# Six chained 3x3 convolutions: the staggered copy of level 2 moves from VectorE to DMA

## The chip, the cores and the metric

The kernel runs on all 8 cores of one Trainium2 chip, one image of the batch on each core, with no exchange between cores. The time is the device time of the slowest core, in microseconds (us). The kernel before takes 533.74 us (median of three runs, 533.33 to 534.74).

## The reference

Input `x` has 8 images of 16 channels and 512x512 pixels, float32. Three residual blocks follow each other, each of two 3x3 convolutions with 16 channels in and out, and then a bias that depends on the position alone is added:

```
for block in 0, 1, 2:
    y = conv3x3(x, w1) + b1
    y = relu(y)
    x = conv3x3(y, w2) + b2 + x
...
h = relu(nd[..., None] * W1[0] + b1)      # nd: a table over row - column
bias = einsum('qkm,mh->qkh', h, W2) + b2
return x + bias.transpose(2, 0, 1)
```

## The kernel before

**Levels and tiles.** The six convolutions are c = 0 to 5. Convolution c reads level c and writes level L = c + 1; level 0 is the input, level 6 the output. Every level is cut into 32 steps (k = 0 to 31). One step of one convolution is a job. For a job TensorE needs two tiles of 128 partitions by 2 x 514 floats: `near(L, k)`, which is the level as computed, and `far(L, k)`, the same rows staggered. Two quadrants (32 partitions each) of a far tile equal those of its own near tile, `near(L, k)`; the other two are those of the next one, `near(L, k + 1)`. So `far(L, k)` is complete only when step k + 1 of the level has been computed.

**How a far tile is made.** For level 2 VectorE computes the near tile (line 665: sums in PSUM + bias + the old level) and then copies the whole tile to `far` (line 678, `far_made`). One job of that level later, `hand_on` overwrites two quadrants of it from the next near tile: on GpSimd (line 440) two copies, or, in the first 15 jobs of the two shared convolutions and at the end (`shared_hand`), one on GpSimd and one on ScalarE (line 550). Both wait for `far_made` and for the next near tile. Each copy adds 16 to `next_in`, and `next_done` waits for 32 per tile. Level 4 is copied by ScalarE (line 583), levels 1, 3 and 5 are written twice by ScalarE from the sums.

**Shared convolutions.** Convolutions 2 and 4 (`SHARED`) also use the sum of the two column parities of both tiles. VectorE makes `near_sums` (line 688), GpSimd `far_sums` (`complete_sums`, line 430), for which GpSimd first waits until the far tile is complete (`next_done`). The result goes from PSUM through ScalarE (line 521), VectorE (line 636) and ScalarE again (lines 531 and 540).

**Order.** Every engine walks the same list of 192 jobs, `JOBS`, made of three strings of convolution numbers:

```
FILL = "000011012210321003210432104321054321054321054321045321"
DRAIN = "453214532154232534345345445555"
PERIOD = "054321"
```

Each engine works strictly in this order, so an instruction that waits holds up all that stands behind it on its engine. That holds for SyncE's queue (SP) too, which issues nearly all transfers: the loads of the input (`load_near` line 255, `load_far` line 258), the weights (line 261), the table `large` (line 310), the first near tile of each level kept in HBM (`keep`, lines 278 to 283), which completes the last far tile (`complete_last`, line 269), and the stores (line 324). At the start, jobs (c, k) follow as (0,0) (0,1) (0,2) (0,3) (1,0) (1,1) (0,4) (1,2) (2,0) (2,1) (1,3) (0,5) (3,0) (2,2), so the first two far tiles of level 2 are used by the ninth and the tenth job.

Of the kernel before, what the change touches and what calls it, by code (L numbers as in the profile page):

```python
# [42 lines left out]
TURNED = (0, 0, 1, 1, 0, 0, 1)  # L43
NEAR = (4, 3, 3, 4, 4, 3)
FAR = (5, 3, 4, 4, 5, 2)
# [4 lines left out]
REDUCE = True  # L50

ACT_FAR = (4,)


FILL = "000011012210321003210432104321054321054321054321045321"
# [50 lines left out]
def conv_kernel(nc, x, weights, small, large, out):  # L106
    with ExitStack() as ctx:  # L107
# [41 lines left out]
        conv_done = [sem(f"conv_done{c}") for c in range(CONVS)]  # L149
        near_made = [None] + [sem(f"near_made{L}") for L in range(1, CONVS + 1)]  # L150
        far_made = [None] + [sem(f"far_made{L}") for L in range(1, CONVS)]
        next_in = [None] + [[sem(f"next_in{L}_{i}") for i in range(FAR[L])] for L in range(1, CONVS)]
# [15 lines left out]
        def quad(q):  # L168
            return slice(Q * q, Q * (q + 1))

        def near(L, k):
            if L == 5 and k >= SPARE:
                return nears[1][:, k - SPARE, :, :]
            return nears[L][:, k % NEAR[L], :, :]

        def far(L, k):
            if L == 5 and k >= SPARE:
                return fars[1][:, k - SPARE, :, :]
            return fars[L][:, k % FAR[L], :, :]
# [29 lines left out]
        def quads_in(L, k):  # L209
            if L == 5 and k >= SPARE:  # L210
                return spare_in[k - SPARE]
            return next_in[L][k % FAR[L]]

        def next_done(L, k):

            if L == 5 and k >= SPARE:
                return spare_in[k - SPARE], 32
            return next_in[L][k % FAR[L]], 32 * (k // FAR[L] + 1)

        shared = ps[:, 2 * SUMS:2 * SUMS + 2, 0:PLANE]  # L220

# [24 lines left out]
        def wait_far_free(engine, L, k):  # L246
            if L == 5 and k >= SPARE:
                engine.wait_ge(conv_done[1], STEPS)
            elif k >= FAR[L]:
                engine.wait_ge(conv_done[L], k - FAR[L] + 1)  # L250

        @block.sync
        def _(sp):
            def load_near(k):
                sp.dma_start(near(0, k), x[k, 0]).then_inc(x_near_in[k % NEAR[0]], 16)

            def load_far(k):
                sp.dma_start(far(0, k), x[k, 1]).then_inc(x_far_in[k % FAR[0]], 16)

            def load_weights(c):  # L260
                sp.dma_start(w_sb[c][:, 0:3, :, :, :], weights[:, c]).then_inc(weights_in[c], 16)

            def complete_last(L):

                k = STEPS - 1
                sp.wait_ge(far_made[L], k + 1)
                sp.wait_ge(kept_in[L], 48 if L % 2 else 64)
                for i, q in enumerate((quad(TURNED[L]), quad(2 + TURNED[L]))):
                    sp.dma_start(far(L, k)[q, :, :], kept[L][i]).then_inc(quads_in(L, k), 16)

            def keep(L):

                src, dst = near(L, 0), kept[L]
                low, high = quad(TURNED[L]), quad(2 + TURNED[L])
                sp.wait_ge(near_made[L], 1)
                if L % 2 == 0:
                    for i, (q, other) in enumerate(((low, high), (high, low))):
                        sp.dma_start(dst[i, :, 0, :], src[q, 1, :]).then_inc(kept_in[L], 16)
                        sp.dma_start(dst[i, :, 1, :], src[other, 0, :]).then_inc(kept_in[L], 16)
                else:  # L280
                    sp.dma_start(dst[0], src[high, :, :]).then_inc(kept_in[L], 16)
                    sp.dma_start(dst[1, :, 0, :], src[low, 1, :]).then_inc(kept_in[L], 16)
                    sp.dma_start(dst[1, :, 1, :], src[low, 0, :]).then_inc(kept_in[L], 16)

            for part in range(SPLIT):
                for k in range(2):
                    cols = first_columns(part)
                    sp.dma_start(near(0, k)[:, :, cols], x[k, 0, :, :, cols]).then_inc(x_first_in[part], 16)
            sp.dma_start(small_sb[:, :], small).then_inc(small_in, 16)
            for k in range(2, COPIED + 1):  # L290
                load_near(k)
            load_far(COPIED)
            load_weights(1)
            for k in range(COPIED + 1, NEAR[0]):
                load_near(k)
            load_far(COPIED + 1)
            load_weights(2)
            sp.wait_ge(padded, 1)
            for c, k in JOBS:
                L = c + 1  # L300
                if c == 0 and k + NEAR[0] < STEPS:
                    sp.wait_ge(conv_done[0], k + 1)
                    load_near(k + NEAR[0])

                if c == 0 and COPIED + 2 + k < FAR[0]:
                    load_far(COPIED + 2 + k)
                if c == 1 and k < 1:
                    load_weights(3)
                elif c == 1 and k == 1:
                    sp.dma_start(large_sb[:, :], large).then_inc(large_in, 16)  # L310
                elif c == 1 and 2 <= k < 4:
                    load_weights(k + 2)
                if L < CONVS and k == 0:
                    keep(L)
                if c == 1 and k + FAR[0] < STEPS:

                    sp.wait_ge(conv_done[0], k + 1)
                    sp.wait_ge(near_made[2], k + 1)
                    load_far(k + FAR[0])
                if L < CONVS and k == STEPS - 1:  # L320
                    complete_last(L)
                if L == CONVS and k < STEPS - 1:
                    sp.wait_ge(near_made[L], k + 1)
                    sp.dma_start(out[k], far(4, k)).then_inc(out_stored[k % FAR[4]], 16)
            for part in range(0, PARTS, 2):
                store_last(sp, part)
            for i in range(FAR[4]):
                sp.wait_ge(out_stored[i], 16 * ((STEPS - 2 - i) // FAR[4] + 1))
            sp.wait_ge(last_stored, 16 * PARTS)
# [96 lines left out]
        def _(pool):  # L426
# [4 lines left out]

            def hand_on(L, k, sums_before):

                pool.wait_ge(far_made[L], k + 1)
                pool.wait_ge(near_made[L], k + 2)
                if sums_before is not None:

                    pool.wait_ge(*sums_before)
                for q in (quad(TURNED[L]), quad(2 + TURNED[L]))[:1 if shared_hand(TURN[L - 1, k + 1]) else 2]:
                    nc.gpsimd.tensor_copy(out=far(L, k)[q, :, :], in_=near(L, k + 1)[q, :, :]).then_inc(  # L440
                        quads_in(L, k), 16)
# [33 lines left out]
            for c, k in JOBS:  # L475
                L = c + 1
# [11 lines left out]
        def _(act):  # L488
# [55 lines left out]

            def hand_on(L, k):

                act.wait_ge(far_made[L], k + 1)
                act.wait_ge(near_made[L], k + 2)
                q = quad(2 + TURNED[L])
                nc.scalar.activation(far(L, k)[q, :, :], near(L, k + 1)[q, :, :], ACT.Copy).then_inc(quads_in(L, k), 16)  # L550
# [21 lines left out]
            for j, (c, k) in enumerate(JOBS):  # L572
                if c % 2 == 0:
                    relu_level(j, c, k)
                if c + 1 in ACT_FAR:
                    L = c + 1
# [22 lines left out]
        def _(dve):  # L599
# [39 lines left out]
            def residual_level(j, c, k):  # L639
# [6 lines left out]
                if L < CONVS:  # L646
                    if k >= NEAR[L]:
                        dve.wait_ge(conv_done[L], k - NEAR[L] + 1)

                        dve.wait_ge(far_made[L], k - NEAR[L] + 1)  # L650
                    if k == NEAR[L]:
                        dve.wait_ge(kept_in[L], 64)
                else:

                    dve.wait_ge(conv_done[4], k + 1)
# [11 lines left out]
                            in1=old[:, strip, :, at], op0=ALU.add, op1=ALU.add)  # L667
                    made.then_inc(near_made[L], 1)
                if L < CONVS:
                    if k >= FAR[L]:  # L670

                        dve.wait_ge(conv_done[L], k - FAR[L] + 1)
                        dve.wait_ge(near_made[L + 2], k - FAR[L] + 1)
                        if L == 4:
                            dve.wait_ge(out_stored[k % FAR[4]], 16 * (k // FAR[4]))
                    dve.wait_ge(near_made[L], k + 1)
                    if L not in ACT_FAR:
                        nc.vector.tensor_copy(out=far(L, k)[:, :, 0:WIDTH - 1],  # L678
                                              in_=near(L, k)[:, :, 0:WIDTH - 1]).then_inc(far_made[L], 1)
                    if L in SHARED:  # L680
                        if k >= NEAR_SUMS[L]:
                            dve.wait_ge(conv_done[L], k - NEAR_SUMS[L] + 1)
                        both = by_parity(L, near(L, k))
                        sum_pairs(near_sums[L][:, k % NEAR_SUMS[L], :, :], both).then_inc(near_sums_made[L], 1)
# [128 lines left out]
```

## Time and profile before

| what | value |
|---|---|
| median of three runs | 533.74 us |
| span of the profiled execution, slowest core (core 6) | 535.7 us |
| spans of the eight cores in it | 530.5 to 535.7 us |
| TensorE matmul busy | 514.0 us, 96% |
| GpSimd busy | 396.3 us, 74% |
| ScalarE busy | 364.3 us, 68% |
| VectorE busy | 345.4 us, 64% |
| moved by DMA | 54.99 MB |

The span runs from the first to the last instruction on the slowest core. The profiled execution's own time is this 535.7 us; it lies 2.0 us above the median of the runs shown. The trace is of core 6 unless a row says otherwise.

### The profile page before, as it was taken

The numbers are of one execution on the slowest core, as the hardware profiler recorded it, in microseconds if no ns is written. First come the engines' busy times: TensorE is split into PE (matmuls) and PEld (weight loads), VectorE is DVE, ScalarE is ACT, GpSimd is POOL, SyncE is SP. The second block draws the span as 40 slices with busy tenths as digits, with TensorE's granted clock in tenths as the row PEclk, the third lists the DMA queues.
The fourth block names the chain that finished last, engine by engine and source line by source line (L and its number), as shares of the span: only waits on it lengthen the run. The fifth ranks groups of instructions, "written<-read, shape, count | busy, mean of one in ns | idle before, by whom it ended". The sixth has DMA issues, their size and how long they took to land. (4 is left out here: it accounts for less than half of the span.)

```text
span 535.7 us, 26314 instructions; the slowest of 8 cores (530.5 to 535.7 us)
## 1 busy us (share of the span) xinstructions
PE 514.0 (96%) x11920; PEld 305.7 (57%) x11920; DVE 345.4 (64%) x374; ACT 364.3 (68%) x434; POOL 396.3 (74%) x380
## 2 busy tenths in 40 slices
PE   6989999999999999999999999999999999998792
PEld 1445554444445555566666667677766677774531
DVE  3286767667766666666766667676666777765432
ACT  2768776767676676676667767766676666777660
POOL 2253697989887888988788788887888988877530
PEclk9999999999999999999999999999999999999887
DMA  8885432332322333323223332322221101210225
GB/s 233 209 233 164 129 101 82 120 122 98 104 90 76 120 122 120 120 83 103 79 105 120 122 120 87 115 83 84 82 82 43 52 14 43 101 56 10 101 82 98
DMA packets 16863, 54.99 MB, mean 103 GB/s; under 512 B 2192, under 2 KB 3984, under 8 KB 16752
## 3 DMA queue, kind: packets, MB, share of 16 engines
q1 hardware_dynamic: 16080, 52.85, 30.0%
q8 instruction: 94, 1.54, 1.2%
q10 hardware_dynamic: 672, 0.46, 0.8%
q14 instruction: 17, 0.14, 0.1%
HBM read 35.15 MB, written 18.16 MB: 99 GB/s over the span
## 5 line engine op out<-in xcount | busy, mean ns | idle before, releaser
L403 PE MATMUL ps<-near,w 64*32 64x256 f32 (+1 forms) x5144 | 471.7, 506 | 8.3 <-issue 4.2
L403 PE MATMUL ps<-far,w 64*32 64x256 f32 (+1 forms) x5144 | 469.4, 506 | 2.3 <-POOL far L440 1.2
L440 POOL COPY far<-near 32x1028 f32<-32x1028 f32 x299 | 320.9, 1073 | 98.5 <-ACT near L531 60.4
L403 PEld LDWEIGHTS ps<-near,w 64*32 64x32 f32 x5144 | 229.8, 107 | 101.4 <-issue 76.3
L403 PEld LDWEIGHTS ps<-far,w 64*32 64x32 f32 x5144 | 219.1, 106 | 96.8 <-issue 71.9
L531 ACT ACTIVATE near<-near 128x1024 f32<-128x1024 f32 x64 | 67.8, 1059 | 99.0 <-DVE near L636 99.0
L665 DVE SCALAR_TENSOR_TENSOR near<-ps,small_sb,far 128x512 f32<-128x512 f32 x128 | 93.2, 774 | 52.3 <-PE ps L403 51.8
L636 DVE TENSOR_TENSOR near<-ps,shared_sb 128x1024 f32<-128x1024 f32 x64 | 84.2, 1315 | 53.0 <-ACT shared_sb L521 30.5
L688 DVE TENSOR_REDUCE near_sums<-near 128x512 f32<-128x1024 f32 x64 | 80.0, 1250 | 7.3 <-DVE near L665 6.0
L665 DVE SCALAR_TENSOR_TENSOR far<-ps,final_bias,far 128x512 f32<-128x512 f32 (+1 forms) x66 | 45.4, 730 | 56.6 <-PE ps L403 56.6
L430 POOL TENSOR_TENSOR far_sums<-far 128x512 f32<-128x512 f32 x64 | 70.4, 1101 | 11.7 <-DMA far<-kept 1.5
L540 ACT ACTIVATE far<-near 128x1024 f32<-128x1024 f32 x64 | 67.8, 1059 | 2.7 <-PE ps L403 0.7
L510 ACT ACTIVATE hidden<-large_sb,small_sb 128x512 f32<-128x512 f32 (+56 forms) x116 | 66.5, 649 | 0.0
L521 ACT ACTIVATE shared_sb<-ps,small_sb 128x512 f32<-128x512 f32 x64 | 43.3, 677 | 10.7 <-PE ps L403 10.6
L536 ACT ACTIVATE near<-ps,small_sb 128x1024 f32<-128x1024 f32 x32 | 35.7, 1114 | 15.4 <-PE ps L403 13.8
L403 PE MATMUL ps<-near_sums,w 64*32 64x256 f32 x512 | 44.6, 383 | 0.0
L403 PE MATMUL ps<-far_sums,w 64*32 64x256 f32 x512 | 44.2, 384 | 0.1
L583 ACT ACTIVATE far<-near 128x1026 f32<-128x1026 f32 x32 | 33.9, 1058 | 15.3 <-DVE near L665 13.6
L678 DVE COPY far<-near 128x1026 f32<-128x1026 f32 x32 | 35.8, 1118 | 3.8
L542 ACT ACTIVATE far<-ps,small_sb 128x1024 f32<-128x1024 f32 x32 | 35.4, 1107 | 0.0
L337 PE MATMUL ps<-hidden,large_sb 64*32 64x512 f32 x464 | 34.1, 603 | 0.0
L403 PEld LDWEIGHTS ps<-near_sums,w 64*32 64x32 f32 x512 | 23.3, 108 | 3.1 <-issue 0.3
(36 smaller groups left out, 85.8 us busy)
## 6 DMA issues: line engine op xcount, KB each, us to landing
near<-x SPq DMA_DIRECT2D x32, 514.0 KB, 5.2
out<-far SPq DMA_DIRECT2D x31, 514.0 KB, 3.7
far<-x SPq DMA_DIRECT2D x29, 514.0 KB, 3.8
far<-kept SPq DMA_DIRECT2D x10, 128.5 KB, 2.4
w<-weights SPq DMA_DIRECT2D x5, 192.0 KB, 8.8
kept<-near SPq DMA_DIRECT2D x14, 64.2 KB, 2.8
large_sb<-large SPq DMA_DIRECT2D x1, 527.0 KB, 7.2
kept<-near SPq DMA_DIRECT2D x3, 128.5 KB, 2.5
```

The source lines that it names most:

```text
L403: mm = pe.matmul(tile, w_sb[c][half(h), i, t, cut, :], src[half(h), f // 2, first:first + count], start=start and L < CONVS, stop=stop)
L430: return nc.gpsimd.tensor_tensor(to, both[:, :, 0, :], both[:, :, 1, :], ALU.add)
L440: nc.gpsimd.tensor_copy(out=far(L, k)[q, :, :], in_=near(L, k + 1)[q, :, :]).then_inc(quads_in(L, k), 16)
L510: made = nc.scalar.activation(rows(k)[:, f, 0:width], dist_sb[:, at:at + width], ACT.Relu, bias=b1, scale=row_sb[:, which:which + 1])
L521: nc.scalar.activation(shared_sb[:, n % 2, :, :], shared, ACT.Identity, bias=bias_sb[:, c:c + 1]).then_inc(shared_read, 1)
L531: nc.scalar.activation(to, to, ACT.Relu).then_inc(near_made[L], 1)
L536: nc.scalar.activation(to, sums(j), ACT.Relu, bias=bias_sb[:, c:c + 1]).then_inc(near_made[L], 1)
L540: nc.scalar.activation(far(L, k)[:, :, 1:COLS + 1], to, ACT.Copy).then_inc(far_made[L], 1)
L636: nc.vector.tensor_tensor(by_parity(L, near(L, k)), sums_by_parity(j, c), both, ALU.add).then_inc(added[c], 1)
L665: made = nc.vector.scalar_tensor_tensor(out=to[:, strip, :, at], in0=sums_by_parity(j + part, c)[:, strip, :, at], scalar=bias, in1=old[:, ...
L678: nc.vector.tensor_copy(out=far(L, k)[:, :, 0:WIDTH - 1], in_=near(L, k)[:, :, 0:WIDTH - 1]).then_inc(far_made[L], 1)
L688: return nc.vector.tensor_reduce(to, src.rearrange("p s o n -> p s n o"), mybir.AxisListType.X, ALU.add)
```

## The change

Level 2 gets a list of its own, `DMA_FAR`. Its full copy on VectorE is gone. In its place SyncE issues two transfers of 32 partitions each (`copy_far`), from `near(2, k)` to the two quadrants of `far(2, k)` that its own near tile fills. They wait for the near tile and for the slot of the far tile to be free. `hand_on` for level 2 no longer waits for `far_made`: it writes the other two quadrants as soon as the slot is free and the next near tile is made (`wait_far_begun`). The two transfers count on the same semaphore as GpSimd's two copies, so `next_done` now waits for 64 per tile: TensorE and `far_sums` wait for the transfers with it. Before a near tile of level 2 is written again, VectorE waits for the convolution that read it, and no longer for `far_made`.

```diff
+DMA_FAR = (2,)
...
-            return next_in[L][k % FAR[L]], 32 * (k // FAR[L] + 1)
+            return next_in[L][k % FAR[L]], (64 if L in DMA_FAR else 32) * (k // FAR[L] + 1)
...
                 engine.wait_ge(conv_done[L], k - FAR[L] + 1)
+                if L in DMA_FAR:
+                    engine.wait_ge(near_made[L + 2], k - FAR[L] + 1)
+
+        def wait_far_begun(engine, L, k):
+
+            if L in DMA_FAR:
+                wait_far_free(engine, L, k)
+            else:
+                engine.wait_ge(far_made[L], k + 1)
...
+            def copy_far(L, k):
+
+                sp.wait_ge(near_made[L], k + 1)
+                wait_far_free(sp, L, k)
+                for q in (quad(1 - TURNED[L]), quad(3 - TURNED[L])):
+                    sp.dma_start(far(L, k)[q, :, :], near(L, k)[q, :, :]).then_inc(quads_in(L, k), 16)
...
                     load_far(k + FAR[0])
+                if L in DMA_FAR:
+                    copy_far(L, k)
...
             def hand_on(L, k, sums_before):
 
-                pool.wait_ge(far_made[L], k + 1)
+                wait_far_begun(pool, L, k)
                 pool.wait_ge(near_made[L], k + 2)
...
-
-                        dve.wait_ge(far_made[L], k - NEAR[L] + 1)
+                        if L not in DMA_FAR:
+                            dve.wait_ge(far_made[L], k - NEAR[L] + 1)
...
-                    if L not in ACT_FAR:
+                    if L not in ACT_FAR and L not in DMA_FAR:
```

On SyncE's queue, this is the place of jobs (1,0), (1,1) and (1,2) before: the four pieces of `keep(2)`, a load of `far(0, 5)`, the table, and the loads behind it.

```order
L278 DMA kept<-near 32x514 [waits near_made2]
L279 DMA kept<-near 32x514
L278 DMA kept<-near 32x514
L279 DMA kept<-near 32x514
L258 DMA far<-x 128x1028 [waits near_made2,conv_done0]
L310 DMA large_sb<-large 128x1054
L258 DMA far<-x 128x1028 [waits near_made2,conv_done0]
L255 DMA near<-x 128x1028 [waits conv_done0]
L261 DMA w<-weights 128x384
L258 DMA far<-x 128x1028 [waits near_made2,conv_done0]
```

The same place after the change (line 301 is `copy_far`):

```order
L289 DMA kept<-near 32x514 [waits near_made2]
L290 DMA kept<-near 32x514
L289 DMA kept<-near 32x514
L290 DMA kept<-near 32x514
L269 DMA far<-x 128x1028 [waits near_made2,conv_done0]
L301 DMA far<-near 32x1028 [waits near_made2]
L301 DMA far<-near 32x1028
L328 DMA large_sb<-large 128x1054
L269 DMA far<-x 128x1028 [waits near_made2,conv_done0]
L301 DMA far<-near 32x1028 [waits near_made2]
L301 DMA far<-near 32x1028
L266 DMA near<-x 128x1028 [waits conv_done0]
L272 DMA w<-weights 128x384
```

Each pair of copies stands behind a load of an input tile of 514 KB, and the second pair also behind the table of 527 KB.

On VectorE, jobs (1,0) and (1,1) before, with the copy between the near tile and its sums:

```order
L665 SCALAR_TENSOR_TENSOR near<-ps,small_sb,far 128x2x256 [waits conv_done1,x_first_copied0,final_bias_made,padded]
L665 SCALAR_TENSOR_TENSOR near<-ps,small_sb,far 128x2x256
L678 COPY far<-near 128x2x513 [waits near_made2]
L688 TENSOR_REDUCE near_sums<-near 128x512
L625 TENSOR_TENSOR w<-w 128x128 [waits weights_in2]
L626 TENSOR_TENSOR w<-w 128x128
L665 SCALAR_TENSOR_TENSOR near<-ps,small_sb,far 128x2x256 [waits x_far_in1,conv_done1]
```

And after:

```order
L685 SCALAR_TENSOR_TENSOR near<-ps,small_sb,far 128x2x256 [waits conv_done1,x_first_copied0,final_bias_made,padded]
L685 SCALAR_TENSOR_TENSOR near<-ps,small_sb,far 128x2x256
L707 TENSOR_REDUCE near_sums<-near 128x512 [waits near_made2]
L645 TENSOR_TENSOR w<-w 128x128 [waits weights_in2]
L646 TENSOR_TENSOR w<-w 128x128
L685 SCALAR_TENSOR_TENSOR near<-ps,small_sb,far 128x2x256 [waits x_far_in1,conv_done1]
```

The copy is gone, and what stood behind it moves up by one instruction.

## Rows read from the trace of the kernel before

**Rows 1.** Slices of the page: TensorE busy, granted clock, DMA share.

```profile
PE   6989999999999999999999999999999999998792
...
PEclk9999999999999999999999999999999999999887
DMA  8885432332322333323223332322221101210225
```

**Rows 2.** Windows: us, busy of each engine, granted clock, DMA share, GB/s.

```profile
0.00:96.40 96.40, 89.29 (x1824) 42.75 (x1832) 59.19 (x71) 66.79 (x70) 52.09 (x60) 0.96 0.56 160
96.40:463.90 367.50, 367.50 (x8762) 229.21 (x8754) 253.21 (x266) 256.05 (x311) 309.11 (x288) 1.00 0.27 93
463.90:535.70 71.80, 57.22 (x1352) 33.79 (x1336) 32.98 (x39) 41.43 (x54) 35.12 (x34) 0.91 0.26 76
```

**Rows 3.** Groups of the page: VectorE's full copy and GpSimd's quadrant copies.

```profile
L440 POOL COPY far<-near 32x1028 f32<-32x1028 f32 x299 | 320.9, 1073 | 98.5 <-ACT near L531 60.4
...
L678 DVE COPY far<-near 128x1026 f32<-128x1026 f32 x32 | 35.8, 1118 | 3.8
```

**Rows 4.** Timeline of VectorE at the first near tiles of level 2.

```profile
26.17 1.69 DVE L665 SCALAR_TENSOR_TENSOR near<-ps,small_sb,far 128x512 f32<-128x512 f32 x2 [10.61 <-PE ps L403]
27.90 1.01 DVE L678 COPY far<-near 128x1026 f32<-128x1026 f32 x1
...
30.38 1.41 DVE L665 SCALAR_TENSOR_TENSOR near<-ps,small_sb,far 128x512 f32<-128x512 f32 x2
31.82 0.69 DVE L678 COPY far<-near 128x1026 f32<-128x1026 f32 x1
```

**Rows 5.** Timeline of SyncE's queue there: start of issue, its length.

```profile
29.68 0.43 SPq L279 DMA_DIRECT2D kept<-near  x1
30.20 0.37 SPq L258 DMA_DIRECT2D far<-x  x1
30.61 0.46 SPq L310 DMA_DIRECT2D large_sb<-large  x1
31.86 0.33 SPq L258 DMA_DIRECT2D far<-x  x1
```

**Rows 6.** The loads issued at 30.20 and at 31.86: KB, us to landing.

```profile
far<-x SPq DMA_DIRECT2D x1, 514.0 KB, 5.4
```
```profile
far<-x SPq DMA_DIRECT2D x1, 514.0 KB, 7.8
```

**Rows 7.** DMA issues of the page: transfers of a quadrant's size in a quiet stretch.

```profile
far<-kept SPq DMA_DIRECT2D x10, 128.5 KB, 2.4
```

**Rows 8.** Timeline of TensorE: jobs (2,0) and (2,1), then (1,3).

```profile
33.48 0.38 PE L403 MATMUL ps<-near,w 64*32 64x256 f32 x1
...
35.60 0.61 PE L403 MATMUL ps<-far,w 64*32 64x256 f32 x8
38.24 0.45 PE L403 MATMUL ps<-near,w 64*32 64x256 f32 x4 [2.03 <-ACT shared_sb L521]
...
42.08 0.64 PE L403 MATMUL ps<-near,w 64*32 64x512 f32 x4
```

**Rows 9.** Windows around jobs (2,0) and (2,1), columns as in rows 2.

```profile
33.40:38.20 4.80, 2.81 (x88) 1.55 (x76) 4.12 (x6) 4.51 (x5) 4.29 (x5) 1.00 0.94 302
38.20:42.10 3.90, 3.86 (x81) 2.99 (x89) 1.11 (x1) 2.69 (x3) 0.34 (x1) 0.56 0.94 315
```

**Rows 10.** Core 7: issue and landing of its far(0, 6), then TensorE.

```profile
32.79 0.38 SPq L258 DMA_DIRECT2D far<-x  x1
```
```profile
far<-x SPq DMA_DIRECT2D x1, 514.0 KB, 10.3
```
```profile
43.55 0.60 PE L403 MATMUL ps<-near,w 64*32 64x512 f32 x3
```

**Rows 11.** Timeline of GpSimd: two copies, then far_sums and two more.

```profile
31.95 1.47 POOL L440 COPY far<-near 32x1028 f32<-32x1028 f32 x1 [3.59 <-DVE near L665]
...
44.95 1.03 POOL L440 COPY far<-near 32x1028 f32<-32x1028 f32 x1 [6.41 <-ACT near L531]
```

**Rows 12.** TensorE's wait in job (3,3) of the fill.

```profile
86.52 0.63 PE L403 MATMUL ps<-far,w 64*32 64x512 f32 x4 [0.58 <-POOL far L440]
```

**Rows 13.** GpSimd, four copies and two sums, and VectorE's copy beside them.

```profile
461.97 4.69 POOL L440 COPY far<-near 32x1028 f32<-32x1028 f32 x4 [0.87 <-ACT near L531]
466.80 2.15 POOL L430 TENSOR_TENSOR far_sums<-far 128x512 f32<-128x512 f32 x2
```
```profile
462.49 1.07 DVE L678 COPY far<-near 128x1026 f32<-128x1026 f32 x1
```

More of the change, by code:

```diff
@@ L265, in complete_last @@
                 k = STEPS - 1
-                sp.wait_ge(far_made[L], k + 1)
+                wait_far_begun(sp, L, k)
                 sp.wait_ge(kept_in[L], 48 if L % 2 else 64)
@@ L545, in hand_on @@
             def hand_on(L, k):
-                act.wait_ge(far_made[L], k + 1)
+                wait_far_begun(act, L, k)
                 act.wait_ge(near_made[L], k + 2)
@@ L669, in residual_level @@
                 if L < CONVS:
[L670 to L675, printed above, removed]
-                    dve.wait_ge(near_made[L], k + 1)
-                    if L not in ACT_FAR:
+                    dve.wait_ge(near_made[L], k + 1)
+                    if L not in ACT_FAR and L not in DMA_FAR:
+                        if k >= FAR[L]:
+                            dve.wait_ge(conv_done[L], k - FAR[L] + 1)
+                            dve.wait_ge(near_made[L + 2], k - FAR[L] + 1)
+                            if L == 4:
+                                dve.wait_ge(out_stored[k % FAR[4]], 16 * (k // FAR[4]))
                         nc.vector.tensor_copy(out=far(L, k)[:, :, 0:WIDTH - 1],
```

## The prediction, on record before the changed kernel ran

> **What bounds the kernel now.** I read the page's slices first. TensorE shows nine tenths or more in all slices but the first few and the last four, and the granted clock dips only at the end [rows 1]. Windows then give the shape in three parts: a fill of 96.4 us in which TensorE is busy for 89.3, a middle of 367.5 us in which it is busy for all 367.5 at a granted clock of 1.00, and a drain of 71.8 us with 57.2 busy [rows 2]. In the middle nobody else's time counts: VectorE works 253 of the 367.5 us, GpSimd 309. A change can only move the time if it makes TensorE wait there, or if it changes the waits of the fill and of the drain. Everything that TensorE loses in the fill is kept to the end, since the middle has no idle time in which to catch up.
>
> **The change in the middle.** It removes 32 copies of 1118 ns on VectorE, 35.8 us of its work [rows 3]. They lie beside TensorE's work, so all but the two or three at the ends are worth nothing by themselves. It adds 64 transfers of 128.5 KB. The page has transfers of this size with a landing after 2.4 us [rows 7]. In the repeating part a far tile of level 2 is not complete before the next near tile, one period of six jobs later (the middle holds 142 jobs, the 32nd to the 173rd, so six take 15.5 us). A landing after 2.4 us, or after 7.8 [rows 6], is hidden by that period. SyncE spends about 0.43 us on each issue [rows 5], 0.9 us per period, in a queue that mostly waits; the load of an input tile behind it is issued 0.9 us later and has buffers of four and five tiles ahead of it. The new waits in front of the pair (`conv_done[2]` and `near_made[4]` of four steps earlier) belong to jobs that come before (1,k) in the list, so nothing is held up behind them. DMA engines are busy for 0.27 of the middle [rows 2], and 8.4 MB more on 54.99 would add a few hundredths. I cost the middle at 0; if its cover were gone, it would be the landing minus 15.5 us per period, and no row comes near that.
>
> **The change in the fill.** Here the cover is thin. The first two far tiles of level 2 are read by the ninth and the tenth job, each four jobs after its near tile. Step by step on core 6:
>
> The first near tile is made at 27.86 (26.17 + 1.69) [rows 4]. SyncE then issues the four kept pieces, until 30.11, and the load of far(0,5) at 30.20 [rows 5]. The new pair goes out behind it, at about 30.6 and 31.0, and the table and the load of far(0,6) slip by 0.9 us. That load landed 5.4 us after its issue, at 35.6 [rows 6]: the transfers in front are still on their way. Job (2,0) begins at 33.48 [rows 8]. So the first pair lands at 33.4 at best (31.0 plus the quiet 2.4 us [rows 7]), and, behind the load at 35.6 plus its own 263 KB at 302 GB/s [rows 9], 0.9 us: 36.5. I take the later end, since large and small transfers of this stretch share one queue and a DMA share of 0.94 leaves no free engine [rows 9].
>
> That would cost 3 us if TensorE had no wait of its own behind it. It has: after (2,0) it waits 2.03 us for ScalarE's read of the shared sums, until 38.24 [rows 8]. With the pair at 36.5, GpSimd makes the sums of (2,0) until 37.7, the read ends about 1 us later than before, and (2,1) could begin at 39.2: 1.0 us lost.
>
> The second pair is what ends last. It is issued behind the table and behind far(0,6), which landed at 31.86 + 7.8 = 39.7 [rows 5, 6]. Four pieces, 526 KB, now lie in front of or beside it; at 302 to 315 GB/s [rows 9] they take 1.7 us. So the second pair lands at about 41.4, and job (2,1), which began at 38.24, can start its far half only then. At a granted clock of 0.56 that job took 3.84 us, until 42.08 [rows 8, 9], which is 2.15 at full clock. It would end at 43.5 at full clock or at 45.2 at the low one: **1.5 to 3.1 us later on core 6**. On core 7 the same load landed at 32.79 + 10.3 = 43.1, and the next job began at 43.55 [rows 10]; 43.1 + 1.7 + 2.15 is 46.95, **3.4 us later**. Core 7's span is 535.5 us, only 0.2 under core 6, so the slowest core would be later by about 3.2. The later tiles of level 2 are safe: between near tile (1,2) and job (2,2) stand five jobs, over 12 us.
>
> The other end of this cost is nothing: if the pieces passed the loads and took 2.4 us from issue, the second pair (issued about 33.3) would land at 35.7, before 38.24.
>
> **What the change gives back.** GpSimd's copy of a quadrant took 1.47 us when VectorE's copy ran beside it (31.82 to 32.51), and 1.03 where none did [rows 4, 11]: 0.4 us. Over the kernel the mean of 1073 ns [rows 3] against 1.03 says about 13 us of GpSimd's time in all. The Trainium skill (SBUF — State Buffer, section Who interferes with whom) says that a VectorE copy in its two-port mode and a GpSimd instruction exclude each other: the second waits until the first is done. The rows agree, and by that rule too the loss ends with the copy. It pays only where TensorE waits for GpSimd. I find two such places. In job (3,3) TensorE waits 0.58 us for GpSimd's copy [rows 12], behind a copy of VectorE that begins beside it: 0.4 us of gain. In the drain four copies take 4.69 us with VectorE's last copy beside them, where four at 1.03 are 4.1 and the gaps between them, and the sums of (2,30) stand behind them [rows 13], for which I take TensorE to wait: again 0.4. VectorE itself is 1.0 us earlier with the second near tile (30.38 was late by the copy at 27.90 [rows 4]), but the tile's user now waits for the DMA. Sum of the gains: 0.8 us; below, nothing, if the next wait (ScalarE's) takes their place.
>
> **Sum.** Plus 3.2, minus 0.8, gives 2.4 us at full clock. TensorE would stand idle for some 5 us in the stretch from 33.5 to 41.4 instead of 2.0, and core 6 already shows the clock at 0.56 behind such a wait [rows 9]. A core that meets it pays up to 1.7 us more. I add 0.5 for it: 2.9 us, 0.5%. The profiled span of 535.7 becomes 538.6; it stood 2.0 above the median of 533.74, so I forecast 536.6.
>
> **Rivals.** *The delay is hidden or absorbed* (no change). For it: in quiet a quadrant lands in 2.4 us [rows 7], and DMA engines need not be late alike. The Trainium skill (DMA: Bandwidth & Descriptors, section Queues, rings and completion order) says that each DMA engine takes its descriptors in ring order and that completion is not FIFO for the issuing engine. The first half of the rule gives the late landing, the second would allow it to shrink a little. Against it: the loads issued at 31.86 took 7.8 us where 5.4 were needed a moment before [rows 6]. If both pairs landed by their own time only, the sum would be -0.8 us, 532.9; if only one half of the delay stays, +0.9, 534.6.
>
> *Faster.* GpSimd, free of VectorE's copy, could be earlier by 0.4 us in each of the five or six periods of the fill and in three of the drain, if its copies ended the waits there each time, while both pairs land in time. That would be about 3 us: 530.7. It decides from the point where the second pair lands before 38.2. Against it: GpSimd mostly waits for ScalarE's near tile, 60.4 of its 98.5 us of idle time [rows 3], and only the one wait in rows 12 shows TensorE behind its copy in the fill.
>
> *Deeper.* The pair of (2,1) lands late and the low clock lies over the work behind it on every core; 3.4 plus 1.7 on core 7 minus 0.8 gives 4.3, 538.0, and with more loads delayed 540.
>
> **How the numbers follow.** A measurement of this kernel can tell about 0.3%, 1.6 us. Late landing with its ordinary price 0.52, with the deeper price 0.18, both slower: 0.70. Hidden or absorbed 0.23, faster 0.07. The likeliest case alone runs from 535.4 to 539. The range from 533.6 to 539.8 leaves out most of the faster case and the far end of the deeper one.
>
> **What would show it.** In the trace after: 64 rows of far<-near on SyncE's queue; the second pair landing after 40 us; TensorE waiting for a DMA or for GpSimd's sums in jobs (2,0) and (2,1), which should show idle time of over 4 us between 33 and 42; the fill's end (first job of convolution 5) at about 99 to 100 instead of 96.4; the middle still 100% busy with the same 367.5 us; GpSimd's mean copy near 1035 ns. The prediction is wrong if the pairs land within 3 us of their issue, if the middle gets idle time, or if the drain changes by more than the 0.4 us that I gave it.

## The result, and the profile after

The changed kernel takes 538.31 us (median of four runs, 536.58 to 538.68) against 533.54 us (four runs of the kernel before, 533.25 to 534.74). The ratio is 1.008, 95% interval 1.0059 to 1.0101: slower, by 4.3 us as the ratio has it and by 4.8 as the medians do. The forecast was 536.6 us, 2.9 us slower, in a range of 533.6 to 539.8.

The slices of the page after, as in [rows 1], show the same kernel: TensorE busy nearly everywhere, a clock dip in the fill and a thin end.

```profile
PE   7979999999999999999999999999999999998883
...
PEclk9998999999999999999999999999999999999998
DMA  8786653532344443333444333344331222211224
```

The windows of core 7, the slowest, divided as in [rows 2]: fill to the first job of convolution 5, middle, drain.

```profile
0.00:99.90 99.90, 91.46 (x1824) 44.25 (x1832) 51.66 (x64) 66.62 (x70) 49.61 (x60) 0.95 0.63 173
99.90:468.30 368.40, 368.40 (x8762) 265.01 (x8754) 227.35 (x241) 256.28 (x312) 300.49 (x288) 1.00 0.37 110
468.30:536.80 68.50, 54.33 (x1352) 33.76 (x1336) 32.58 (x38) 41.45 (x54) 34.79 (x34) 0.97 0.28 83
```

The fill ends at 99.9, where it ended at 96.4 on core 6 before [rows 2] and at 97.9 on core 7. The middle has TensorE busy for all of its 368.4 us, and VectorE works 227 us there instead of 253. The last row looks better than before, and so the spans compare more kindly (536.8 against 535.7) than the times. Most of that is this one execution's own: its clock at the end was 0.97 and not 0.91, and two experiments below whose drain is this kernel's to the instruction (the copies issued early, and the second tile by VectorE) took 69.8 and 69.4 us from job (4,26) to the end (mean of the cores), like the kernel before with 69.6, where this execution took 67.6. Six more profiles with the same drain took 68.2 to 69.0, so the drain varies by over 1.5 us between executions. The profiled execution of before also lay above its median. So the comparison goes by stretches, read from TensorE's instructions, the first matmul of a job to the first matmul of another, as a mean over the eight cores. "Again" is a second profile on another chip. In some executions, whatever the kernel, the cores of a die run longer at a lower granted clock; such executions are left out of every ratio and such cores of every mean, so that after again is a mean over six.

| us, mean of the cores | (2,0) to (2,1) | (2,1) to (1,3) | (1,3) to (3,0) | (3,0) to (2,2) | (2,2) to (0,6) | (2,0) to (0,6) |
|---|---|---|---|---|---|---|
| before | 4.8 | 3.1 | 5.3 | 3.0 | 5.1 | 21.3 |
| before again | 4.8 | 2.9 | 5.3 | 2.9 | 5.1 | 21.1 |
| after | 6.4 | 5.1 | 5.5 | 2.8 | 5.2 | 25.0 |
| after again | 6.1 | 5.3 | 5.6 | 2.7 | 5.1 | 24.9 |

Jobs (2,0) and (2,1) hold the loss: 1.3 to 1.6 us up to the start of (2,1) and 2.0 to 2.4 us within it. From (0,6) to the first job of convolution 5 the change gives 0.2 to 0.3 us back (41.6 and 41.5 before, 41.4 and 41.2 after).

Both jobs together, from the start of (2,0) to that of (1,3), divide into idle time and busy time of TensorE. The last column is an estimate from the records of each core: the busy time times the share of the clock that was not granted in it.

| us, mean of the cores, (2,0) to (1,3) | in all | idle | busy | of the busy time, lost to the low clock |
|---|---|---|---|---|
| before | 7.9 | 2.4 | 5.4 | 0.3 |
| before again | 7.7 | 2.1 | 5.7 | 0.6 |
| after | 11.5 | 4.3 | 7.2 | 1.9 |
| after again | 11.4 | 4.2 | 7.2 | 1.7 |

Of the 3.7 us that the two jobs lose, about 2.0 are idle time and about 1.3 are the low clock. Before, the clock fell in them on two of the eight cores, and on three in the second profile. After, it fell on every core of both means, and cost each of the first profile's eight cores 1.2 to 2.9 us.

SyncE's queue on core 7 around the first two pairs, as in [rows 5]: start of issue, its length, line, what is copied.

```profile
29.45 0.37 SPq L269 DMA_DIRECT2D far<-x  x1
29.86 1.24 SPq L301 DMA_DIRECT2D far<-near  x2
31.14 0.57 SPq L328 DMA_DIRECT2D large_sb<-large  x1
31.81 0.46 SPq L269 DMA_DIRECT2D far<-x  x1
32.31 1.29 SPq L301 DMA_DIRECT2D far<-near  x2
```

What the two pairs took from issue to landing (KB, then the median of two in us):

```profile
far<-near SPq DMA_DIRECT2D x2, 128.5 KB, 5.9
```
```profile
far<-near SPq DMA_DIRECT2D x2, 128.5 KB, 8.2
```

The second copy of the first pair landed at 36.67, that of the second at 41.84. TensorE's timeline on core 7 follows each by 0.05 us, and then shows the end of (2,1):

```profile
36.72 0.42 PE L423 MATMUL ps<-far,w 64*32 64x256 f32 x4 [2.92 <-DMA far<-near]
...
41.89 0.65 PE L423 MATMUL ps<-far,w 64*32 64x256 f32 x4 [1.03 <-DMA far<-near]
...
45.21 0.60 PE L423 MATMUL ps<-near,w 64*32 64x512 f32 x4
```

Such a row names in brackets the idle time before it and what ended it. In the first row four matmuls take 0.42 us, in the second 0.65: the lower clock. The windows of the stretch (columns as in rows 2, the third from the end is the granted clock, the second the DMA share):

```profile
33.20:36.70 3.50, 0.59 (x16) 0.11 (x4) 1.41 (x2) 2.63 (x3) 0.00 (x0) 1.00 0.98 284
36.70:39.80 3.10, 2.94 (x71) 1.62 (x76) 0.00 (x0) 0.69 (x1) 2.78 (x3) 0.75 1.04 315
39.80:45.20 5.40, 4.37 (x80) 1.96 (x80) 2.36 (x2) 2.15 (x3) 1.48 (x2) 0.51 0.89 266
45.20:58.10 12.90, 12.90 (x288) 7.64 (x280) 9.58 (x17) 10.74 (x12) 4.19 (x4) 1.00 0.57 155
```

TensorE works 0.59 of 3.50 us while the first pair is on its way, and then does (2,1) at a clock of 0.51, close to the lower of its two levels (1.2 of 2.4 GHz); from 45.2 on it is never idle again in this stretch. The DMA engines are full until then (0.89 to 1.04) and about half busy behind it (0.57). In the groups of the page, GpSimd's copies, as in [rows 3], its sums with what their waits come from, and the 64 new transfers:

```profile
L460 POOL COPY far<-near 32x1028 f32<-32x1028 f32 x299 | 310.0, 1037 | 107.0 <-ACT near L551 70.2
...
L450 POOL TENSOR_TENSOR far_sums<-far 128x512 f32<-128x512 f32 x64 | 70.1, 1096 | 18.6 <-DMA far<-near 7.0
...
far<-near SPq DMA_DIRECT2D x64, 128.5 KB, 4.6
```

The list of waits of core 7 over the whole kernel (us in total, times, longest) has each of these DMA waits just twice, at the first two tiles. On the other cores it is the same, so the other 30 pairs were waited for by nobody:

```profile
POOL far_sums L450 <- DMA far<-near: 7.0, 2, 5.2
...
PE ps L423 <- DMA far<-near: 4.0, 2, 2.9
```

### The profile page after: what moved, and what is told of

Its sections match the earlier page's. It is cut to its first block and busy times, and to the rows that moved or that the text cites. A ratio compares the mean times of both kernels' runs of the same rounds, so it can differ in the third digit from the quotient of the medians.

```text
span 536.8 us, 26318 instructions; the slowest of 8 cores (530.9 to 536.8 us)
## 1 busy us (share of the span) xinstructions
PE 514.2 (96%) x11920; PEld 343.0 (64%) x11920; DVE 311.6 (58%) x342; ACT 364.4 (68%) x434; POOL 384.9 (72%) x380
## 5 line engine op out<-in xcount | busy, mean ns | idle before, releaser
L460 POOL COPY far<-near 32x1028 f32<-32x1028 f32 x299 | 310.0, 1037 | 107.0 <-ACT near L551 70.2
L423 PEld LDWEIGHTS ps<-near,w 64*32 64x32 f32 x5144 | 232.4, 107 | 79.4 <-issue 25.4
L656 DVE TENSOR_TENSOR near<-ps,shared_sb 128x1024 f32<-128x1024 f32 x64 | 83.1, 1299 | 61.6 <-ACT shared_sb L541 43.0
L423 PE MATMUL ps<-near_sums,w 64*32 64x256 f32 x512 | 45.8, 379 | 0.0
L423 PE MATMUL ps<-far_sums,w 64*32 64x256 f32 x512 | 45.2, 382 | 0.1
L357 PE MATMUL ps<-hidden,large_sb 64*32 64x512 f32 x464 | 35.8, 589 | 1.1 <-ACT hidden L530 1.1
L357 PEld LDWEIGHTS ps<-hidden,large_sb 64*32 64x32 f32 x464 | 15.5, 106 | 8.7 <-issue 2.5
## 6 DMA issues: line engine op xcount, KB each, us to landing
far<-near SPq DMA_DIRECT2D x64, 128.5 KB, 4.6
far<-kept SPq DMA_DIRECT2D x10, 128.5 KB, 2.5
```

The lines of the kernel that those rows point to most:

```text
L357: mm = pe.matmul(to[quad(f), h, at:at + count], w2[half(h), :], rows(k)[half(h), f, at:at + count], start=True, stop=False)
L423: mm = pe.matmul(tile, w_sb[c][half(h), i, t, cut, :], src[half(h), f // 2, first:first + count], start=start and L < CONVS, stop=stop)
L656: nc.vector.tensor_tensor(by_parity(L, near(L, k)), sums_by_parity(j, c), both, ALU.add).then_inc(added[c], 1)
```

## The experiments

Theory A: the whole loss is the late landing of the first two pairs. Theory B: the other 30 pairs cost something too (traffic, time on SyncE's queue). Theory C, which came up for the remedy: it is the place in the queue, or the bandwidth, that makes them late. All kernels are edits of the changed kernel unless said otherwise. The expectations speak of the stretch from (2,0) to (0,6), which takes 21.3 us before (21.1 again, 21.2 on the mean) and 25.0 after (24.9 again).

**The first two tiles by VectorE again.** The 30 other pairs stay DMA. `by_dma(L, k)` takes the place of `L in DMA_FAR` in the copies and their waits.

```diff
+def by_dma(L, k):
+    return L in DMA_FAR and k >= 2
```

> The changed kernel, but far tiles 0 and 1 of level 2 are copied by VectorE as before; the 30 later ones by DMA. Theory A (the price is the late landing of the pairs of tiles 0 and 1, behind the loads of the fill; nothing else costs): the whole loss of 4.8 us goes and GpSimd's freedom in job (3,3) stays, so 532.9 to 533.7 us, ratio to the kernel before 0.999 to 1.000. Theory B (a part of the loss is the extra traffic and the issues of the other 30 pairs, which show as short waits in the middle): 534.5 to 537, ratio 1.002 to 1.006.

The ratio was 0.9978 (0.9946 to 1.001), the stretch 21.6 us. No core waits for a transfer of level 2. The 30 pairs, 7.9 MB and 60 issues, cost nothing that can be seen, and the first two tiles hold all of the loss: A stands, B falls.

**The first two pairs at the head of their jobs.** SyncE issues them before the weights, the kept pieces and the loads.

```diff
+                if L in DMA_FAR and k < 2:
+                    copy_far(L, k)
...
-                if L in DMA_FAR:
+                if L in DMA_FAR and k >= 2:
                     copy_far(L, k)
```

> The changed kernel, with the pairs of tiles 0 and 1 issued first in their job: ahead of the weights, the kept pieces and the load of the input tile. Theory A, order in the queue: pair 0 lands about 3 us after its near tile, before TensorE wants it; pair 1 stays behind one load (far(0,5)) but is ahead of the table and of far(0,6), so it lands near 36.5 instead of 41.8, and the loss is gone: 533 to 534 us, ratio 0.999 to 1.001. Rival C (the stretch is short of bandwidth as a whole, and the order in the queue matters little): TensorE's waits for the pairs remain, 536 to 538 us.

The ratio was 1.0016 (0.9981 to 1.0051), the stretch 22.7 us, so between the two expectations. On core 7 the first pair now landed 2.7 us after its issue, nearly as in quiet (2.4 to 4.4 us over the eight cores), and nobody waited for it. The second, behind the load of far(0,5), still took 5.0 and 6.7 us there. TensorE's timeline on core 0: the first row is (2,1) beginning behind ScalarE, as in [rows 8], the second its wait for the pair.

```profile
36.84 0.64 PE L425 MATMUL ps<-near,w 64*32 64x256 f32 x8 [1.52 <-ACT shared_sb L543]
...
39.86 0.65 PE L425 MATMUL ps<-far,w 64*32 64x256 f32 x4 [2.39 <-DMA far<-near]
```

Up to (2,1) nothing is lost: (2,0) takes 4.0 us, 0.8 less than before. Within (2,1) the second pair costs 1.5 us (4.5 against 3.0), where it was 2.0 to 2.4. A further 0.9 us goes behind (2,2): on four cores TensorE stood idle for 0.3 to 2.0 us around job (1,4), and the trace names no cause. An earlier place heals the first pair and about a third of the second.

**The first two pairs on ScalarE's queue.** ScalarE issues them itself at jobs (1,0) and (1,1), and SyncE the others.

```diff
-                if L in DMA_FAR:
+                if L in DMA_FAR and k >= 2:
                     copy_far(L, k)
...
+                if c + 1 in DMA_FAR and k < 2:
+                    L = c + 1
+                    act.wait_ge(near_made[L], k + 1)
+                    for q in (quad(1 - TURNED[L]), quad(3 - TURNED[L])):
+                        act.dma_start(far(L, k)[q, :, :], near(L, k)[q, :, :]).then_inc(quads_in(L, k), 16)
```

> The changed kernel, with the pairs of tiles 0 and 1 issued by ScalarE, on its own queue, right after their near tiles; the later ones by SyncE. Theory A (the pairs wait behind the loads of SyncE's queue, not for bandwidth): they land 2.5 to 4 us after issue, before 36, and the time is 533 to 534.5 us. Rival C (bandwidth): they land 5 us or more after issue, and 535 to 538 us. ScalarE's issues cost at most 1 us of its own time, where it waits anyhow.

The ratio was 1.0014 (0.9971 to 1.0057), the stretch 21.7 us. The first pair, with nothing ahead of it, took 2.5 to 4.7 us over the eight cores, much as it did when issued early on SyncE's queue. No load stands before the second pair in this queue either, and still it took 6.8 and 8.7 us on core 7 (5.4 to 8.5 on the others). On core 0 the median of the second pair's two copies was 6.9:

```profile
far<-near ACTq DMA_DIRECT2D x2, 128.5 KB, 6.9
```

What healed most of the fill is that both pairs set out earlier, by 2.9 and 2.3 us as measured from the start of (2,0), since the kept pieces, the loads and the table no longer stand ahead. By the issuing queue alone (theory C's one half) the second pair should have landed like transfers in quiet; it did not, beside a DMA share of 0.97 on core 0 (28 to 37 us) and 0.87 on core 7 (30 to 40 us). The Trainium skill (DMA: Bandwidth & Descriptors, section Issuing engines are not separate DMA queues) says that transfers started by several engines run on the same DMA engines and that a second issuer saves only time of issue. The trace agrees: the second pair started earlier and landed no faster (5.4 to 8.7 us from this queue, 4.4 to 7.1 when issued early on SyncE's).

The price is on ScalarE. (2,0) to (2,1) took 4.9 us, where the early pairs took 4.0: on core 0 TensorE waited 2.40 us for ScalarE's read of the shared sums, and 1.52 there. That the issues themselves make this read late is likely, but no run parts them from ScalarE's other work.

**No copy at all.** Level 2's own two quadrants are neither copied by VectorE nor by DMA; this kernel leaves out that work. At the start GpSimd zeroes the whole far buffer of level 2, and not only its edges.

```diff
-            return next_in[L][k % FAR[L]], (64 if L in DMA_FAR else 32) * (k // FAR[L] + 1)
+            return next_in[L][k % FAR[L]], 32 * (k // FAR[L] + 1)
...
-                if L in DMA_FAR:
-                    copy_far(L, k)
```

> Leaves out work: the two quadrants of each far tile of level 2 that come from its own near tile are never filled (zeros at first, then whatever stands there), neither by VectorE nor by DMA; GpSimd's part and all other work are as in the changed kernel. It gives what the removal of VectorE's copy is worth by itself. Theory A: 0.4 to 0.8 us under the kernel before, 532.7 to 533.1 us, and the changed kernel is 5.2 to 5.6 us above this one, all of it between 31 and 46 us of the fill. Rival D (VectorE's copy was a cover for nothing, and its removal alone already moves the time up, by clock or otherwise): 534 or more.

The ratio was 0.9963 (0.9927 to 0.9999), the stretch 20.6 us, from (0,6) to the first job of convolution 5 41.3 us instead of 41.6. So taking VectorE's copy away brings about 0.6 us at the first tiles and 0.3 behind them, if nothing has to take its place. GpSimd's shorter copies are in it. This is no hard bound: the last experiment below reached 20.3 us, and here TensorE stood idle around (2,1) and (1,3) on four cores for 0.3 to 2.0 us without a cause that the trace names.

**Both kernels again.** On one further chip, to see what a stretch and a total vary by.

> The kernel before, unchanged, for a second profile of it on the chip of the following runs. Theory A: from the start of job (2,0) to that of (0,6) about 21.3 us on the mean of the cores, the middle (jobs (5,0) to (4,26)) 367.5 to 367.9 on each core. If the short waits of the middle that the changed kernel shows (up to 2 us on one core) appear here too, they do not belong to the change.

> The changed kernel, unchanged, on the chip of the following runs: the stretch from (2,0) to (0,6) at 25.0 us again, the ratio to the kernel before 1.005 to 1.010.

Before again: ratio 1.0012 (0.9981 to 1.0044). After again: 1.0073 (1.0043 to 1.0102), with a mean span of the cores of 535.6 us against 531.9. Both are in the tables above. The second profile of before also answers a question on the middle: it took 367.5 to 370.4 us on its eight cores, as after did (367.5 to 369.4); the expectation of 367.5 to 367.9 missed. A window of its middle on core 1 shows TensorE busy for 363.71 of 364.40 us, in the kernel without any of these DMAs:

```profile
95.60:460.00 364.40, 363.71 (x8652) 275.67 (x8644) 246.14 (x260) 252.18 (x306) 304.04 (x283) 1.00 0.29 93
```

The 0.9 us by which core 7's middle is longer than [rows 2] can't be put down to the change.

**The first pair alone.** Tile 0 and tiles from 2 on by DMA, tile 1 by VectorE.

```diff
+    return L in DMA_FAR and k != 1
```

> The changed kernel, but far tile 1 of level 2 is copied by VectorE as before; tile 0 and all from 2 on by DMA. Theory A as predicted (the second pair ends last and carries most of the price): the stretch from (2,0) to (0,6) takes 22 to 23 us instead of 25.0, and the ratio to the kernel before falls to 1.001 to 1.003. Rival E (the first pair alone sets the time, since (2,0), its sums and ScalarE's read stand in a row behind it): 24 to 25 us, ratio 1.004 to 1.008.

A miss: the stretch took 23.8 us, between the two cases, and the ratio of 1.0072 (1.0039 to 1.0106) is the one of rival E. The first pair alone costs most of the loss. By jobs: (2,0) to (2,1) 6.1 us, 1.3 over before; (2,1) 2.9, nothing; (3,0) to (2,2) 3.9, 0.9 over. The last of these I had not seen. TensorE on core 0:

```profile
34.13 0.42 PE L428 MATMUL ps<-far,w 64*32 64x256 f32 x4 [2.19 <-DMA far<-near]
...
37.06 0.64 PE L428 MATMUL ps<-near,w 64*32 64x256 f32 x8 [0.19 <-issue]
```

The 2.0 us for ScalarE before (2,1) do shrink, here to 0.2, as the forecast had it. But (2,0) and (2,1) also make the first two near tiles of level 3, and job (3,0) reads both, since two quadrants of its far tile come from the second. TensorE meets a wait for ScalarE's copy of one of them inside (3,0). Before, on core 0:

```profile
45.09 0.63 PE L403 MATMUL ps<-far,w 64*32 64x512 f32 x4 [0.17 <-ACT far L550]
```

With the first pair alone, on core 0:

```profile
46.89 0.63 PE L428 MATMUL ps<-far,w 64*32 64x512 f32 x4 [0.48 <-ACT far L575]
```

The chain behind this copy begins with VectorE's addition for (2,0): ScalarE makes the first near tile from it, then its far tile, then reads the shared sums of (2,1), and makes the second near tile, its far tile and the copy, in this order in one queue. On VectorE an instruction stands in front of the addition. Before, on core 0, it ran ahead of the late step (`near_sums` of the third near tile, L688, then the addition for (2,0), L636):

```profile
34.60 1.22 DVE L688 TENSOR_REDUCE near_sums<-near 128x512 f32<-128x1024 f32 x1
...
36.36 1.23 DVE L636 TENSOR_TENSOR near<-ps,shared_sb 128x1024 f32<-128x1024 f32 x1 [0.54 <-ACT shared_sb L521]
```

With the first pair alone, on core 0, `near_sums` (L712) waits for the convolution that reads the buffer it writes, which is the late (2,0), and the addition (L661) waits behind it:

```profile
37.01 1.24 DVE L712 TENSOR_REDUCE near_sums<-near 128x512 f32<-128x1024 f32 x1 [3.96 <-PE ps L428]
38.17 1.22 DVE L661 TENSOR_TENSOR near<-ps,shared_sb 128x1024 f32<-128x1024 f32 x1
```

The addition begins 1.8 us later (38.17 against 36.36), and 1.8 us later TensorE gets the copy in (3,0) (46.89 against 45.09). ScalarE's read for (2,0) was only 0.5 us later (36.08 against 35.57). So the 1.2 us of `near_sums`, which were hidden, come to lie between (2,0) and its tile. This is read from the traces; no experiment moved `near_sums` alone. Where (2,1) itself is slow, TensorE comes later to (3,0) and finds the copy made: before, (3,0) took 3.5 to 3.6 us on the three cores that did (2,1) in 2.2 us, and 2.6 us on the other five.

**The table one job later.** The table and the weights behind it leave the place between the two pairs.

```diff
-                elif c == 1 and k == 1:
+                elif c == 1 and k == 2:
...
-                elif c == 1 and 2 <= k < 4:
-                    load_weights(k + 2)
+                elif c == 1 and 3 <= k < 5:
+                    load_weights(k + 1)
```

> The changed kernel, with the table of 527 KB (and the weights behind it) issued one job of convolution 1 later, behind the pair of tile 1 and not ahead of it. Theory A: the second pair lands about 2 us earlier, near 39.8, and the stretch from (2,0) to (0,6) takes 23 to 23.7 us instead of 25.0, the time 1.3 to 2 us less than the changed kernel's. Rival E (the first pair alone sets the time): the stretch stays above 24.5 us.

Ratio 1.0072 (1.0041 to 1.0104), stretch 23.9 us, between the expectations. (2,1) took 3.2 us instead of 5.1: without 527 KB ahead of it the second pair is in time on seven cores, and TensorE waits for it on one. But (3,0) to (2,2) took 3.8, as with the first pair alone, and the stretch got only 1.0 to 1.1 us shorter, which the ratios (1.0073 for the changed kernel on this chip) don't resolve. As soon as the second pair's delay goes, the first pair's second price shows behind it.

**The second pair alone, not the first.** Tile 0 by VectorE, the others by DMA.

```diff
+    return L in DMA_FAR and k >= 1
```

> The changed kernel, but far tile 0 of level 2 is copied by VectorE as before; tile 1 and all later ones by DMA: the reverse of the run with the first pair alone, whose stretch from (2,0) to (0,6) took 23.8 us against 21.1 before and 25.0 with both. If the two pairs' prices stand in a row, this one takes 25.0 - 23.8 + 21.1 = 22.3 us. If they overlap (the one that lands last sets the time, whichever it is), it takes 23 to 24.5 us.

Ratio 1.0088 (1.0062 to 1.0114), stretch 24.4 us. TensorE on core 0, where the copies had a median landing of 6.6 us:

```profile
36.49 0.64 PE L428 MATMUL ps<-near,w 64*32 64x256 f32 x8 [2.46 <-ACT shared_sb L546]
...
38.38 0.65 PE L428 MATMUL ps<-far,w 64*32 64x256 f32 x4 [1.25 <-DMA far<-near]
```

Here the full 2.46 us for ScalarE come first and the wait for the DMA on top, with the low clock over (2,1) on every core: (2,1) took 6.2 us, 3.2 over before, of which the clock takes 1.8 by the estimate above, while (3,0) to (2,2) was 2.6. With the first pair alone the clock fell in the two jobs on two of eight cores. By the stretch, the first pair alone costs 2.6 us (23.8 less 21.2), the second alone 3.2 and both 3.8. They overlap and do not add, as the expectation's second case had it.

**The first tile by GpSimd, the second by VectorE.** A version meant to beat both: GpSimd, idle then, copies the two quadrants of tile 0.

```diff
+    return L in DMA_FAR and k != 1
...
-                if L in DMA_FAR:
+                if by_dma(L, k) and k > 0:
                     copy_far(L, k)
...
+                if L in DMA_FAR and k == 0:
+                    pool.wait_ge(near_made[L], 1)
+                    for q in (quad(1 - TURNED[L]), quad(3 - TURNED[L])):
+                        nc.gpsimd.tensor_copy(out=far(L, 0)[q, :, :], in_=near(L, 0)[q, :, :]).then_inc(quads_in(L, 0), 16)
```

> Far tile 0 of level 2 gets its own two quadrants from GpSimd, which stands idle there for 3.6 us, tile 1 from VectorE as before, all later tiles by DMA. No transfer is waited for in the fill and one of VectorE's two early copies is gone. Theory A: the stretch from (2,0) to (0,6) takes 20.7 to 21.3 us, the fill behind it 41.2, the time 0 to 1.4 us under the kernel before (the run with no copy at all, 1.4 us under it on the mean of the cores, is the bound): ratio 0.997 to 1.000. Rival: GpSimd's two copies push its later ones back and TensorE waits for them, stretch 22 us or more.

The stretch was 20.3 us, 0.9 under before and a little under the expectation, and no core waits for a transfer. On core 0 the wait for ScalarE is 1.57 us where it was 2.02:

```profile
38.03 0.42 PE L428 MATMUL ps<-near,w 64*32 64x256 f32 x4 [1.57 <-ACT shared_sb L550]
```

The mean core was 0.6 us shorter than before on that chip, but the ratio is 1.001 (0.9992 to 1.0027): the best version of the change is not distinguishable from the kernel before.

The stretches of all the experiments by job, as in the first table above:

| us, mean of eight cores | (2,0) to (2,1) | (2,1) to (1,3) | (1,3) to (3,0) | (3,0) to (2,2) | (2,2) to (0,6) | (2,0) to (0,6) |
|---|---|---|---|---|---|---|
| first two tiles by VectorE | 4.8 | 2.7 | 5.5 | 3.0 | 5.6 | 21.6 |
| pairs issued early | 4.0 | 4.5 | 5.5 | 2.7 | 6.0 | 22.7 |
| pairs on ScalarE's queue | 4.9 | 3.7 | 5.4 | 2.6 | 5.1 | 21.7 |
| no copy | 4.1 | 2.9 | 5.6 | 2.9 | 5.2 | 20.6 |
| first pair alone | 6.1 | 2.9 | 5.5 | 3.9 | 5.4 | 23.8 |
| table later | 6.0 | 3.2 | 5.5 | 3.8 | 5.4 | 23.9 |
| second pair alone | 4.9 | 6.2 | 5.8 | 2.6 | 4.9 | 24.4 |
| first tile by GpSimd | 4.2 | 2.6 | 5.5 | 2.8 | 5.3 | 20.3 |

Between two profiles of one kernel a single column of it varies by up to 0.3 us, and so does the last one.

## Why the forecast came out as it did

**The middle costs nothing.** Right. TensorE is busy throughout, 30 of 32 pairs are waited for by nobody, and handing just the first two back to VectorE restored the time.

**The first pair lands at 36.5.** Right as a landing: 36.67 on core 7, and 36.06 on core 6, for which it was worked out. Its price was too small. Forecast 1.0 us, since the wait for ScalarE would absorb the rest; measured 1.3 at (2,1), and 0.9 more in (3,0) where the second pair does not cover it. The step that failed is that I followed (2,0) to the job that starts next, and not to the tile that it produces.

**The second pair lands at 41.4 or later and ends last.** Right: its last copy landed at 41.36 on core 6 and at 41.84 on core 7. But it landed earlier there than the 44.8 (43.1 plus 1.7) that I gave to core 7; the latest of the eight cores was 42.90. Loads of that stretch lie between 5.4 and 10.3 us [rows 6, 10], and one row was no basis for a core's forecast.

**The low clock, 0.5 us: mis-sized.** It was taken for something that some cores meet. It came on all eight, and cost about 1.3 us more than before on the mean.

**The sum of the loss.** Forecast 3.2 + 0.5 = 3.7 us; measured 3.6 to 3.9 in the stretch from (2,0) to (0,6). The agreement is luck. The 3.2 us were to be waiting; the wait grew by 2.0 us on the mean, and the rest, 0.3 to 0.4 us, is longer busy time at full clock. Some of it lies in (2,0): on the three cores that did it at full clock TensorE was busy for 3.2 us, and for 2.7 to 3.0 us before. The first matmuls of its near half ran there without those of the far half beside them, which would account for it. The clock made up what the wait fell short.

**The gain of 0.8 us: mis-sized.** Measured 0.2 to 0.3. GpSimd's copies did shorten to 1037 ns, as forecast. In the fill, TensorE's wait in (3,3) fell from 0.58 us, on most cores, to 0.22, which is the 0.4 of the forecast; of it 0.2 to 0.3 us stayed to the end of the fill. In the drain, from (4,26) to (3,30) 0.4 us was gained (18.1 to 17.8), and from there to (4,30) 0.4 was lost again (19.3 to 19.7): the next wait took its place, which the prediction named as its lower bound. The whole drain of the profiled execution was 2.0 us shorter than before, which is more than the 0.4 us that the prediction set as a sign against itself. The eight other profiles with this drain took 68.2 to 69.8 us, where the two of before took 69.6. So most of the 2.0 us is scatter; a true gain of about 1 us behind (4,30) is not excluded.

**From 2.9 to 4.3.** Of this, 0.5 us is the gain that did not come. The stretches of the profiles account for about 3.5 us in all (3.6 to 3.9 less 0.2 to 0.3), and the mean span of the cores on the other chip rose by 3.7. The ratios, which go by the slowest core, give 4.3 and 3.9 with some 1.1 and 1.6 to either side. The remainder is inside these, and I can't place it. Before, TensorE also stood idle in (2,1) for 0.4 to 2.0 us on three cores without a cause that the trace names; after it did not, so against that profile the stretches may show the loss up to 0.5 us too small.

**The rivals.** *Hidden or absorbed* fell: the pairs were waited for on all eight cores. *Faster* is closed off by the kernel without any copy: even that gains less than 1 us at the start. *Deeper* was nearer than the likeliest case, in its time (538.0, where 538.3 was measured and 536.6 forecast) and in its low clock, which lay over the two jobs on every core and cost up to 2.9 us. Its wait of 3.4 us did not come on the mean, nor did its gain of 0.8.

## What to carry to other kernels

A copy that moves from a compute engine to DMA is free where a period covers its landing, and is paid in full at the fill, where the first tiles are read a few jobs after they are made and the loads of the start fill the DMA engines. Such a wait has a second price beside its length: here the low clock behind it made up a third of the loss. Hand the first tiles back to an engine and judge the rest apart. When a job is delayed, follow it to the tile it produces, through each engine's queue, and not only to the job that starts next; and where two delays stand in a row, removing one may just uncover the other.

## What the runs showed of the hardware that was not expected

- On core 7, a transfer of 128.5 KB within the core's memory landed after 2.7 us in front of the loads (median of two), after 5.9 behind one load of 514 KB and after 8.2 behind two and a table. From another engine's queue, with only a pair of its own kind in front, it still took 6.8 and 8.7 us at a DMA share of 0.87.
- Where the low clock falls after such waits differs from core to core. On core 7 the granted clock was 0.75 over the rest of (2,0) and 0.51 over (2,1), which from the landing on took 3.3 us. Core 2, with waits of 2.91 and 0.85 us, had the low clock over (2,0) and was back at full clock for (2,1), as the windows of its two jobs show:

```profile
33.70:38.80 5.10, 4.24 (x82) 2.32 (x82) 0.90 (x1) 0.69 (x1) 3.16 (x3) 0.67 1.03 277
38.80:42.40 3.60, 3.46 (x100) 1.97 (x108) 1.47 (x2) 2.07 (x3) 1.10 (x1) 1.00 0.92 267
```
